# An audio tower's block: the last group's normalisation, residual products, scale, rounding and stores reordered, and the bias rows on partitions 0 and 32

## What was changed

It has four parts. At the start, the bias rows come as one row of 512, are split on VectorE into partitions 0 and 32 of `row2`, and group 0's bias product comes behind its three token products instead of ahead of them; the rotary products of beta and the split of the score bias move one and two steps later in VectorE's program. Around the last group, three residual products stand ahead of the second last group's transposes and the others behind; the scales of the second normalisation get a buffer per parity; the last two groups' transposes go to two banks; and the last maximum is one reduction over the last group and the maximum of the others. Of the scales, the two that the rounding needs come first. At the end, the last pair's sum and difference are split by group, the last group's difference and its product by tile, and the stores of the 112-token ends are three (4, 2 and 2 groups) instead of two (4 and 4); the last group's first two tiles are copied by ScalarE and its third by VectorE.

```diff
-        rowf = sb("rowf", [FOLD, NROW // FOLD])
-        rowp = sb("rowp", [FOLD, 2, NROW // FOLD], F32R)
+        rowf = sb("rowf", [1, NROW])
         row2 = sb("row2", [128, NROW], F32R)
-        row1 = sb("row1", [1, D])
         ones2 = sb("ones2", [128, 128], F32R)
         zeros = sb("zeros", [128, 512], BF16)
...
-        yn = [sb(f"yn{p}", [128, NT, D]) for p in (0, 1)]
+        yn_row = [sb(f"yn{p}", [128, NT * D + 1]) for p in (0, 1)]
+        yn = [row_[:, 0:NT * D].rearrange("p (j d) -> p j d", j=NT) for row_ in yn_row]
...
-        ffn_ps = (*ring, *kv_ps, *h_ps, so_ps, tr_ps)
+        ffn_ps = (*ring, *kv_ps, *h_ps, tr_ps, so_ps)
...
+        def yT_bank(g):
+
+            return so_ps if g.last() else tr_ps
...
+        def store_ends(eng, lo, hi):
...
             load_x(Group(0, 0))
-            sp.dma_start(rowf[:, :], rows).then_inc(row_in, 16)
             sp.dma_start(wuv[:, :], uv_t).then_inc(uv_in, 16)
...
-            for n in range(OUT_DVE):
+            for n in range(G - 1):
                 sp.wait_ge(out_ready, n + 1)
                 store_tiles(sp, n)
-                if n == G // 2:
-                    store_ends(sp, 0)
+                if n == 3:
+                    store_ends(sp, 0, 4)
+                if n == 5:
+                    store_ends(sp, 4, 6)
             sp.wait_ge(last_ready, 1)
-            store_ends(sp, 1)
-            sp.wait_ge(out_done, 16 * (G + 2))
+            store_ends(sp, 6, 8)
+            sp.wait_ge(out_done, 16 * (G + 3))
...
-                        wait(pe, yT_ready, g.n)
+                        if g.last():
+                            pe.wait_ge(h2_ready, G)
+                        else:
+                            wait(pe, yT_ready, g.n)
                     for j, t0 in enumerate(TILE):
-                        last = nc.tensor.transpose(tr_ps[:, t0:t0 + 128], yn[g.par][:, j, :], ident)
+                        last = nc.tensor.transpose(yT_bank(g)[:, t0:t0 + 128], yn[g.par][:, j, :], ident)
...
                     if g.first():
-                        pe.wait_ge(ones_ready, 1)
-                        pe.wait_ge(row1_in, 16)
-                        mm(to, ones2[0:1, :].bitcast(F32), row1[:, :].unsqueeze(1).to_broadcast([1, NT, D]),
-                           start=True, stop=False)
                         pe.wait_ge(tokw_in, 16)
                     wait(pe, x_in[g.par], 16 * (g.pair + 1))
                     for j, t0 in enumerate(TILE):
-                        last = mm(ps[:, j * D:(j + 1) * D], xT[g.par][:, t0:t0 + 128], wtok[:, :],
-                                  start=(j == 0 and not g.first()), stop=(g.first() and j == NT - 1))
+                        mm(ps[:, j * D:(j + 1) * D], xT[g.par][:, t0:t0 + 128], wtok[:, :],
+                           start=(j == 0), stop=False)
                     if g.first():
-                        last.then_inc(h_ready, 1)
-                    else:
-                        if g.c == 1:
-                            pe.wait_ge(rows_ready, 2 * 16)
-                        mm(to, ones2[:, :], row2[:, R_B:R_B + D].unsqueeze(1).to_broadcast([128, NT, D]),
-                           start=False, stop=True).then_inc(h_ready, 1)
+                        pe.wait_ge(ones_ready, 1)
+                        pe.wait_ge(tokb_ready, 1)
+                    mm(to, ones2[:, :], row2[:, R_B:R_B + D].unsqueeze(1).to_broadcast([128, NT, D]),
+                       start=False, stop=True).then_inc(h_ready, 1)
...
+                    if g.first():
+                        pe.wait_ge(rows_ready, 1)
...
                 if k.last():
                     pe.wait_ge(h2_kept, G - 2)
                     pe.wait_ge(silu_done, 5 * G)
-                    for n in range(G - 2):
+                    for n in range(3):
                         residual(n)
+                if (k + -1).last():
+                    residual(3)
+                    residual(4)
                 if not (k + 1).last():
                     transpose_output(k + -1)
...
-            pe.wait_ge(h2_ready, G)
             pe.wait_ge(xmax_part, 1)
-            spread(so_ps, xmag).then_inc(xmax_all, 1)
-            pe.wait_ge(scales_ready, 1)
-            residual(G - 2)
+            pe.wait_ge(yT_ready, G - 1)
+            spread(tr_ps, xmag).then_inc(xmax_all, 1)
+            residual(5)
             pe.wait_ge(yT_ready, G)
-            residual(G - 1)
+            residual(7)
+            pe.wait_ge(shift_ready, 1)
+            residual(6)
             pe.wait_ge(wout_ready, 1)
+
+            def product(n, j, bank_, lo, stop):
+                q, t0 = n // 2, n % 2 * T + TILE[j]
+                return mm(bank_[:, lo:lo + D], yq[q][:, t0:t0 + 128], wout[:, :], start=False, stop=stop)
+
             for n in range(G):
-                q, g = n // 2, n % 2
-                pe.wait_ge(yq_ready, q + 1 if n < G - 1 else PAIRS + 1)
-                for j, t0 in enumerate(TILE):
-                    last = mm(ffn_ps[n][:, j * D:(j + 1) * D], yq[q][:, g * T + t0:g * T + t0 + 128],
-                              wout[:, :], start=False, stop=(j == NT - 1))
-                last.then_inc(ffn_ready, 1)
+                pe.wait_ge(yq_ready, n // 2 + 1 if n < G - 1 else PAIRS + 1)
+                if n < G - 1:
+                    for j in range(NT):
+                        last = product(n, j, ffn_ps[n], j * D, j == NT - 1)
+                    last.then_inc(ffn_ready, 1)
+                if n == 3:
+
+                    pe.wait_ge(out_ready, 1)
+                    mm(ffn_ps[0][:, 0:D], ident, hcur[(G - 1) % 2][:, (NT - 1) * D:NT * D], start=True, stop=False)
+            product(G - 1, 0, ffn_ps[G - 1], 0, False)
+            product(G - 1, 1, ffn_ps[G - 1], D, True).then_inc(ffn_ready, 1)
+            pe.wait_ge(yq_ready, PAIRS + 2)
+            product(G - 1, 2, ffn_ps[0], 0, True).then_inc(ffn_ready, 1)
...
-            act.dma_start(row1[:, :], rows[0:D * FOLD // NROW, :].rearrange("a b -> (a b)").unsqueeze(0)).then_inc(row1_in, 16)
             act.dma_start(wtok[:, :], tok_w).then_inc(tokw_in, 16)
+            act.dma_start(rowf[:, :], rows).then_inc(row_in, 16)
...
-                if k.last() or g.last():
+                if k.last():
 
                     wait(act, offset2_ready, g.n + 1)
-                    for j in range(NT - 1 if g.last() else 0, NT):
+                    for j in range(NT):
                         last = run(yn[g.par][:, j, :], hcur[g.par][:, j * D:(j + 1) * D], ACT.Identity,
-                                   scale=rr2[:, j:j + 1], bias=nmr2[:, j:j + 1])
-                    last.then_inc(yn_rest_ready if g.last() else yn_ready, 1)
-                if not (k + 2).last():
+                                   scale=rr2[g.par][:, j:j + 1], bias=nmr2[g.par][:, j:j + 1])
+                    last.then_inc(yn_ready, 1)
+                if not (k + 2).last() and not k.last():
...
+            def step_past_last():
+
+                wait(act, offset2_ready, G)
+                p = (G - 1) % 2
+                run(yn[p][:, NT - 1, :], hcur[p][:, (NT - 1) * D:], ACT.Identity,
+                    scale=rr2[p][:, NT - 1:NT], bias=nmr2[p][:, NT - 1:NT]).then_inc(yn_rest_ready, 1)
+                transposed_output(Group(0, G - 2))
+                transposed_output(Group(0, G - 1))
+
+            steps(act, step, G - 1)
+            step_past_last()
+
+
+
+            for n in range(G - 3, G - 1):
+                magnitudes(Group(0, n))
+            act.wait_ge(gain_out, 1)
             act.wait_ge(wq_ready, 1)
             run(wout[:, :], wq[:, :], ACT.Copy, scale=xmag[:, 4:5]).then_inc(wout_ready, 1)
-            for n in range(G - 3, G):
-                magnitudes(Group(0, n))
-            for n in range(OUT_DVE):
+            magnitudes(Group(0, G - 1))
+            for n in range(G):
                 act.wait_ge(ffn_ready, n + 1)
-                run(h2[:, n * NT * D:(n + 1) * NT * D], ffn_ps[n][:, 0:NT * D], ACT.Copy).then_inc(out_ready, 1)
-            act.wait_ge(last_ready, 1)
+                width = NT * D if n < G - 1 else (NT - 1) * D
+                run(h2[:, n * NT * D:n * NT * D + width], ffn_ps[n][:, 0:width], ACT.Copy).then_inc(out_ready, 1)
+            act.wait_ge(out_ready, G)
             store_tiles(act, G - 1)
...
-            pool.wait_ge(parts_ready, 1)
-            pool.wait_ge(padded, 1)
-            for i in range(2):
-                pool.dma_start(row2[i:i + 1, :], rowp[:, i, :]).then_inc(rows_ready, 16)
...
-                        pool.wait_ge(yn_ready, g.n)
-                    nc.gpsimd.tensor_tensor(rr2[:, :], powin2[:, :], expo[:, 0:NT], ALU.pow).then_inc(pow2_ready, 1)
+                        pool.wait_ge(yn_ready, g.n - 1)
+                    nc.gpsimd.tensor_tensor(rr2[g.par][:, :], powin2[:, :], expo[:, 0:NT], ALU.pow).then_inc(pow2_ready, 1)
...
+            v.memset(row2[:, :].bitcast(F32), 0.0)
             link(v.memset(ones2[:, :].bitcast(F32), 0.0))
```

(110 more changed lines are left out.)

2 lines of the change are left out of this document (removed).

## The program it belongs to

```python
h = patches(x) @ W + b                                # 32 sequences x 92 tokens, 128 wide
n = layernorm(h)
xn = n / max(norm(n) / sqrt(128), eps) * ln_g
u, v, base = split(silu(xn @ uv_w.T + uv_b))          # 256, 256, 128
q, k = rope(base * gamma + beta)
kern = square(relu((q @ k.T + w_bias[toeplitz]) / sqrt(128)))
h = h + n + (u * (kern @ v)) @ o_w.T + o_b
y = layernorm(h)
s = 448 / max(abs(y)) ; t = 448 / max(abs(weight))    # one maximum over all tokens
out = h + (fp8(y * s) @ fp8(weight.T * t)) / (s * t)
```

## Where the time went without the edit

| | before |
|---|---|
| median of 3 runs | 111.27 us (111.21 to 111.58) |
| profiled execution, its own time | 111.51 us |
| profiled execution, span | 109.6 us |
| PE busy | 98.5 us (90%) |
| DVE busy | 78.7 us (72%) |
| ACT busy | 66.0 us (60%) |
| POOL busy | 46.2 us (42%) |
| chain that ended last | PE 77%, DVE 11%, ACT 4%, issue 4% |

### Its profile

One profiled execution on the slowest core, in us unless ns is written; L12 is line 12 of the kernel. 1 busy time (PEld: TensorE's weight loads), 2 busy tenths in 40 slices (PEclk: granted clock), 3 DMA queues, 4 the chain that ended last, 5 costly groups with the idle time before them and its releaser, 6 DMA issues.

```text
span 109.6 us, 2075 instructions
## 1 busy us (share of the span) xinstructions
PE 98.5 (90%) x689; PEld 87.0 (79%) x689; DVE 78.7 (72%) x287; ACT 66.0 (60%) x154; POOL 46.2 (42%) x60
## 2 busy tenths in 40 slices
PE   5996699799999999999999999999999995699840
PEld 2382398699999999999999999999999962469830
DVE  3159648866894995997699499397974984799920
ACT  3121778593894788598399479968734143513610
POOL 1456434707069447926916954753361330000000
PEclk9999999999999999999999999999999999655996
DMA  2950004041031005005003001200000000001585
GB/s 84 255 127 32 0 12 125 9 96 41 0 81 57 6 22 118 0 0 138 6 3 69 0 0 29 49 0 0 0 0 0 6 0 0 0 3 48 144 232 127
DMA packets 6620, 5.26 MB, mean 48 GB/s; under 512 B 977, under 2 KB 6482, under 8 KB 6610
## 3 DMA queue, kind: packets, MB, share of 16 engines
q1 hardware_dynamic: 6096, 4.93, 17.6%
q10 hardware_dynamic: 418, 0.20, 0.7%
q0 software_dynamic: 96, 0.00, 0.1%
HBM read 2.30 MB, written 1.51 MB: 35 GB/s over the span
## 4 chain that ended last, share of the span: by engine, by line
PE 77%; DVE 11%; ACT 4%; issue 4%; DVEq 0%
PE bank L447 13%; PE bank L473 10%; PE bank L308 7%; PE bank L310 7%; PE bank L309 7%; PE bank L399 5%; PE bank L345 5%; DVE summed L974 4%; PE bank L368 4%; PE bank L415 3%; PE bank L322 3%; PE bank L432 3%; PE bank L362 2%; DVE coarse L968 2%; PE bank L499 1%
## 5 line engine op out<-in xcount | busy, mean ns | idle before, releaser
L650 POOL TENSOR_TENSOR pcos<-base,con 128x368 f32<-128x368 f32 x8 | 7.8, 975 | 19.6 <-ACT base L517 19.6
L447 PE MATMUL bank<-kern,vv 92*128 92x92 f32 x128 | 15.4, 274 | 0.0
L775 DVE SCALAR_TENSOR_TENSOR prod<-bank,uT 128x368 f32<-128x368 f32 x16 | 8.5, 536 | 9.2 <-PE bank L447 9.2
L447 PEld LDWEIGHTS bank<-kern,vv 92*128 92x128 f32 x128 | 14.9, 192 | 0.2 <-issue 0.2
L517 ACT ACTIVATE uT<-bank,col 128x368 f32<-128x368 f32 x16 | 8.3, 563 | 9.5 <-PE bank L310 9.4
L563 ACT ACTIVATE xn<-bank,nmrx,rxg 128x128 f32<-128x128 f32 x24 | 9.2, 458 | 5.2 <-DVE nmrx L855 5.2
L473 PE MATMUL bank<-wo,prod 128*128 128x128 f32 x96 | 12.0, 274 | 0.0
L473 PEld LDWEIGHTS bank<-wo,prod 128*128 128x128 f32 x96 | 11.8, 191 | 0.0
L659 POOL TENSOR_TENSOR psin<-bswp,con 128x368 f32<-128x368 f32 x8 | 7.8, 970 | 7.9 <-DMA bswp<-base 7.9
L668 POOL TENSOR_TENSOR rr<-powin,expo 128x3 f32<-128x3 f32 x8 | 7.2, 904 | 8.9 <-DVE powin L820 6.4
L688 POOL TENSOR_TENSOR rr<-powin,expo 128x6 f32<-128x6 f32 x7 | 10.2, 1459 | 1.8 <-DVE powin L882 1.8
(11 more groups left out here) (124 smaller groups left out, 244.3 us busy)
## 6 DMA issues: line engine op xcount, KB each, us to landing
xT<-patches SPq DMA_DIRECT2D x8, 184.0 KB, 2.6
bswp<-base SPq DMA_DIRECT2D x14, 92.0 KB, 2.1
out<-h SPq DMA_DIRECT2D x7, 128.0 KB, 1.8
out<-h SPq DMA_DIRECT2D x2, 224.0 KB, 2.7
wuv<-uv_t SPq DMA_DIRECT2D x1, 320.0 KB, 4.1
con<-consts SPq DMA_DIRECT2D x1, 156.0 KB, 4.1
wo<-o_t SPq DMA_DIRECT2D x1, 128.0 KB, 3.2
out<-h ACTq DMA_DIRECT2D x1, 128.0 KB, 3.3
```

The lines of the kernel that those rows point to most:

```text
L447: last = mm(per_batch(kv_ps[c], b), vv[g.par][:, b, c * 128:(c + 1) * 128], per_batch(kern[g.par], b), start=True, stop=True)
L775: v.scalar_tensor_tensor(prod[g.par][:, c, :], kv_ps[c][:, 0:T], 1.0 / D, uT[g.par][:, c, :], ALU.mult, ALU.mult).then_inc(prod_ready, 1)
```

## Timing with the edit

The edit saved 3.9% of the run time.

The changed kernel takes 106.83 us (106.81 to 107.3, four runs) against 111.24 us (111.14 to 111.58): the ratio is 0.961, 95% interval 0.959 to 0.963, or 4.4 us less. The profiled execution took 106.84 us, with a span of 105.0 us. A few marks in the two traces show where the time went. Each is the start of the first instruction of its kind, from the timeline, or for the products of L447 and L473 from the chain of waits, where an instruction counts from the end of the one before it.

What follows compares the result with a forecast made beforehand. TensorE is nearly always busy between start and last group, so an earlier start carries through; the ends are chains of short operations. 111.27 - 1.1 - 1.6 - 0.6 gives about 108.0 us, range 106.9 to 109.5.

Steps and rivals of the forecast that it cites:

- the last term: Rounding's end: last pair split by group, more copies side by side, last stores 112 KB less; 0.6 us.
- The arithmetic part: Last pair's sum (0.98 us) and differences (0.99 us), split by group: first half ready 0.5 us earlier.
- The store part: End of the kernel: last stores carry 112 KB less, counted within the 0.6 us from rounding to end.
- The start: Group 0: bias behind token products and rotary products moved, part returning ahead of groups 1 and 2; 1.1 us.
- the forecast's own difference: Start: 1.1 us in all, of which group 0's statistics come some 0.9 us earlier through the bias product's move.
- The gap of 0.7 us: Group 0: GpSimd's power ends at 9.45, gain starts at 10.17 behind VectorE's rotary products; moving them saves up to 0.7 us.
- The maximum: Last group: reduction and spread wait behind residual products and transposes; reordering gives 1.5 us, reordered scales about 0.1 us.
- The way to a slower kernel: Groups 1 and 2 delayed 1.8 us, transfers swallow the start, lower clock at last products: about 111.8 us; slower 0.03.

## Afterwards

### Why the prediction was right in direction and too small

The forecast was 108.0 us, 106.9 to 109.5, as the sum of 1.1 us from the start, 1.6 us up to the maximum and its scales, and 0.6 us from the rounding to the end. Measured were 106.83 us: faster, as forecast, but by 4.4 us instead of 3.2, and just below the range.

**The main cause of the outcome** is three delays taken out at three places, none of them in the loop between. Put back alone, the old start (group 0's bias product ahead of its token products, the bias rows moved by two transfers, the rotary products in VectorE's first step) took 108.26 us (1.4 us more). The old orders around the last group (six residual products ahead of the second last group's transposes, ScalarE's copy of those ahead of its tile of the last group) took 108.55 us (1.7 us more, 1.4 us of it in the trace at that place), and the old cut of the last store, 224 KB and not 112 KB, 108.08 us (1.25 us more). With all three put back the kernel took 110.73 us, so they hold 3.9 us of the 4.4, and the merged maximum, the reordered scales and the split of the last pair together 0.45 us.

**The step that failed is the size of the last term**, "more copies run side by side and the last stores carry 112 KB less. I count 0.6 us". It measured 1.34 us between the start of the last pair's rounding and the end of the span. The arithmetic part was about right: 0.35 us to the issue of the last store. The store part, for which the term left 0.1 us beside the 0.5 us of the halved sum, was 1.0 us: from that issue to the end the span took 3.73 us before, 2.74 us after, and 3.85 us when only the last transfer was made 224 KB again. The transfer was counted by its bytes; what it cost was mostly a tail in which about one engine of the 16 moved the rest at 20 to 31 GB/s.

**The start was mis-sized too**, 1.1 us for 1.4. That the statistics come 0.9 us earlier was nearly right (6.68 to 5.65 us). That moving the rotary products brings group 0 0.7 us, and that some returns ahead of groups 1 and 2, was right in kind: with them put back alone the kernel took 107.02 us, so the net is 0.2 us by the medians, within the noise of those runs, as the forecast's own difference (1.1 less 0.9) had it. The return did not come as the forecast had it, as VectorE's work alone: the moved work also pushed one 128x3 operation of group 1 behind the start of a GpSimd pass, where it took 0.95 us (13.27 to 14.22) against 0.16 us with the rotary products put back. The gap of 0.7 us itself was read too simply: the rotary products end at 9.62 us, and a cast and the split of the score bias, which were moved as well, fill the rest. So by subtraction the miss is in the bias rows and the loads and products reordered with them, 1.24 us and not 0.9. One part of it shows in the traces: behind the statistics one VectorE operation took 0.47 us before and 0.17 us after (the last section has its rows).

**The maximum was right**, 1.6 us forecast and 1.73 us in the traces, and for the reason given: the residual products held TensorE, the transposes behind them ScalarE's copy, and that the tile for which the reduction waited. The two orders did not weigh the same, though. With only the residual products put first again, the kernel took 107.92 us and the spread of the maximum came 0.41 us later at that place (0.55 us more came from a later load at the start), against 1.38 us for the reduction with ScalarE's copy put first too: with the tile ahead of the copy, late transposes hold only the spread. The copy put first alone was not tried.

**The way to a slower kernel** that the forecast named, moved VectorE work delaying groups 1 and 2, transfers swallowing the early start and a lower clock at the last products, did not come about. The moved VectorE work does delay group 1's scaling (14.25 us against 13.62 us with the products put back), but group 0 is scaled 0.57 us earlier, and the first product of scores with v comes at 23.27 against 23.33 us. Input transfers swallowed nothing, though the start now hangs on them: the old start put back cost its full 1.4 us. The last products met no lower clock. In the changed kernel TensorE's granted clock was 1.00 (2.4 GHz) to their end. In the kernel before it was 0.50 (1.2 GHz) from 94.1 to 100.8 us, after three microseconds from 91 us on in which TensorE was busy for 0.39, 0.55 and 0.46 us, and 1.00 again in the last pair's products. The clock line of the page before, in 40 slices of the span:

```profile
PEclk9999999999999999999999999999999999655996
```

That stretch is not where the 4.4 us came from: the pairs' rounding on VectorE began 2.30 us apart before and 2.30 to 2.38 us apart after, and runs of the kernel before whose mean granted clock was 1.00 took 111.02 to 111.69 us.

### What to carry to other kernels

Price the last transfer by a measured tail from issue to end, not by its bytes: cutting the last store in two, with the first half sent earlier, was worth nearly as much here as the reordering of the whole start. Where a global reduction ends a pipeline, follow its last input back through every engine's program order; one copy placed ahead of one small tile on ScalarE, and products that had time ahead of the transposes it copies, together held the whole kernel for 1.4 us. Work moved out of one group's path lands in another's: look at the next group's rows, and at what GpSimd does beside them, before counting the gain.

### What the hardware showed that was not expected

**A store's tail on few engines.** With the 224 KB transfer at the end, the 16 engines' busy share fell to a tenth and below for the last 0.7 us, at 20 to 31 GB/s, where with 112 KB the rate fell from 205 to 21 GB/s within 0.2 us and the transfers were over. The kernel before shows the same view: share 0.16 and 45 GB/s in the microsecond from 108.1 us. Why one engine is left over was not tried.

**VectorE's small operations ended with GpSimd's pass.** These are rows of the timeline of the kernel before:

```profile
6.67 1.53 POOL L643 TENSOR_TENSOR wuvl<-wuv,wuvh 128x640 fp32r<-128x640 f32 x1 [1.38 <-ACT wuvh L513]
...
7.41 0.31 DVE L871 BATCH_NORM_AGGREGATE mv<-bn 128x2 f32<-128x6 f32 x3
7.76 0.47 DVE L878 TENSOR_SCALAR guard<-mv 128x3 f32<-128x3 f32 x1
```

GpSimd's pass over the weights ends at 8.20 and the 128x3 operation at 8.23. With the old start put back alone the two ended at 7.99 and 8.02, with all three parts put back at 8.09 and 8.11, and in the changed kernel, where the weights land earlier and the pass is over at 6.70, the same operation took 0.17 us. The aggregation in front of it ran through in 0.31 us beside the pass. In the changed kernel it befell another operation, with two inputs from SBUF: the mean times the gain of group 1 (L885, 128x3) ran from 13.27 to 14.22 beside a GpSimd pass from 13.23 to 14.21, 0.95 us, where it took 0.16 us with the rotary products put back and GpSimd idle beside it. The Trainium skill, "SBUF — State Buffer", section "SBUF: two separate sides", says that GpSimd and an operation of VectorE in a two-port mode, or with two inputs from SBUF beside a GpSimd operation that reads SBUF, take a shared port pair as an exclusive lock, and that the one that comes second "fully blocks". These rows agree with a lock, at 0.3 us on the chain before and 0.8 us on the chain after; in which mode the first operation, with one input, ran, no run shows.

**Filling products can hold what they are to serve.** The six clock-keeping products stand ahead of group 0's transposes and behind group 1's token products, so the landing of group 1's patches (5.78 us in the changed kernel, 6.08 us in the kernel with only the residual products put back) and the products' own stretch (2.27 and 2.59 us) decide when group 0 goes on, 10.02 or 10.63 us, though its input was ready at 9.84 and 9.71 us. The pace of TensorE enters too: with the rotary products put back, group 1's token products took 0.94 us and the six filling products 1.47 us in the timeline, against 1.65 and 2.47 us in the changed kernel, at a granted clock of 1.00 in both. Why the pace differed stays open.
